# A tabled schedule for a chunked RWKV-7 scan: token operations on single scan steps, folded weights and mixes, one drain iteration fewer

**Profiler page.** The page is one execution under the profiler, slowest core; times in us unless marked ns, Lnnn a source line. Parts: engine busy times, 40 slices in busy tenths (PEclk is TensorE's granted clock), DMA queues, the critical chain, the costliest instruction groups (busy, mean ns, idle before and its releaser), DMA issues.

```text
span 1340.8 us, 18152 instructions
## 1 busy us (share of the span) xinstructions
PE 1109.0 (83%) x4819; PEld 568.4 (42%) x4819; DVE 980.0 (73%) x2368; ACT 707.1 (53%) x1087; POOL 614.5 (46%) x869
## 2 busy tenths in 40 slices
PE   3576767988988987988888987898889888889896
PEld 1233334444444444444444444444344444444332
DVE  2367786879798786979688895979688797967311
ACT  1534455556565545656365555656365665634454
POOL 0145454455555554555455453555455554555200
PEclk9867688899999998999899998999899999999998
DMA  2000000000000000000000000000000000000000
GB/s 105 0 9 1 16 0 17 1 17 1 24 1 24 1 12 14 8 16 0 24 0 23 1 8 16 0 24 0 24 0 8 16 16 0 1 16 17 0 8 16
DMA packets 7442, 16.35 MB, mean 12 GB/s; under 512 B 956, under 2 KB 956, under 8 KB 7240
## 3 DMA queue, kind: packets, MB, share of 16 engines
q1 hardware_dynamic: 7368, 15.58, 3.4%
HBM read 11.38 MB, written 4.19 MB: 12 GB/s over the span
## 4 chain that ended last, share of the span: by engine, by line
PE 38%; DVE 37%; issue 18%; ACT 4%; DMA 1%; DVEq 1%; SPq 0%; POOL 0%; ACTq 0%; POOLq 0%
DVE state L903 7%; PE sa_ps L365 7%; DVE upd L899 6%; PE fin_a L542 5%; PE pre_b L312 4%; PE pre_a L312 3%; PE mid_ps L312 3%; DVE s_a L889 3%; PE vb_ps L312 3%; DVE kv L877 2%; PE fin_b L542 2%; PE mid_ps L496 2%; PE fin_a L312 2%; DVE y L1051 2%; PE pre_a L424 1%
## 5 line engine op out<-in xcount | busy, mean ns | idle before, releaser
L1099 POOL TENSOR_TENSOR plus_kv<-state,kv 128x128 f32<-128x128 f32 x512 | 284.4, 555 | 575.7 <-DVE state L903 537.9
L365 PE MATMUL sa_ps<-s_a,con 128*128 128x128 f32 x1024 | 240.9, 319 | 150.9 <-DVE s_a L889 144.6
L365 PEld LDWEIGHTS sa_ps<-s_a,con 128*128 128x128 f32 x1024 | 181.2, 202 | 431.1 <-DVE s_a L889 374.1
L899 DVE TENSOR_TENSOR upd<-sa_ps,b_t 128x128 f32<-128x128 f32 x512 | 145.3, 284 | 168.9 <-PE sa_ps L365 168.2
L1092 POOL TENSOR_TENSOR s_r<-state,r_t 128x256 f32<-128x256 f32 x256 | 217.8, 851 | 1.0 <-DVE state L903 1.0
L903 DVE TENSOR_TENSOR state<-upd,plus_kv 128x128 f32<-128x128 f32 x512 | 153.6, 300 | 17.7
L889 DVE TENSOR_TENSOR s_a<-state,a_t 128x128 f32<-128x128 f32 x512 | 149.7, 292 | 19.0 <-DVE state L903 1.3
L542 PE MATMUL fin_b<-h_e,mat 128*128 128x512 f32 x256 | 131.1, 610 | 11.7 <-ACT pick L777 11.0
L542 PE MATMUL fin_a<-h_e,mat 128*128 128x512 f32 x256 | 122.1, 593 | 0.0
L345 PE MATMUL vb_ps<-con,val_rep 128*128 128x128 f32 x512 | 84.6, 291 | 13.9 <-ACT val_rep L597 7.7
L877 DVE TENSOR_TENSOR kv<-vb_ps,k_t 128x512 f32<-128x512 f32 x128 | 87.5, 684 | 1.8 <-PE vb_ps L345 1.6
(11 more groups left out here) (191 smaller groups left out, 2050.9 us busy)
## 6 DMA issues: line engine op xcount, KB each, us to landing
x_in<-xT SPq DMA_DIRECT2D x16, 256.0 KB, 2.7
x_res<-xT SPq DMA_DIRECT2D x16, 256.0 KB, 2.8
outT<-res SPq DMA_DIRECT2D x16, 256.0 KB, 2.0
mat<-mats SPq DMA_DIRECT2D x1, 2306.0 KB
con<-consts SPq DMA_DIRECT2D x1, 584.0 KB, 3.5
hid<-b SPq DMA_DIRECT2D x3, 8.0 KB
vec<-vecs SPq DMA_DIRECT2D x1, 11.5 KB, 3.5
```

The lines of the kernel that those rows point to most:

```text
L365: mm(sa_ps[:, 0:STATE], k("sum8"), s_a[:], start=True, stop=True).then_inc(s["sa"], 1)
L899: tt(ib(upd[:]), ib(sa_ps[:, 0:STATE]), over_i(b_t[c.slot][:, t * B:(t + 1) * B]), ALU.mult).then_inc(s["upd"], 1)
L1099: tt(plus_kv[:, (t % 2) * STATE:(t % 2 + 1) * STATE], st(t), kv[:, at:at + STATE], ALU.add).then_inc(s["plus_kv"], 1)
```

**Timings so far.**

- time, median of 3 runs: 1334.06 us (1333.65 to 1337.86)
- profiled execution: 1342.32 us, span 1340.8 us
- TensorE busy: 1109.0 us (83%), 4819 instructions
- VectorE busy: 980.0 us (73%), 2368 instructions
- ScalarE busy: 707.1 us (53%)
- GpSimd busy: 614.5 us (46%)
- mean granted TensorE clock: 0.939
- chain that ended last: TensorE 38%, VectorE 37%, issue 18%, ScalarE 4%
- first and last state of the scan start at: 69.9 us, 1248.6 us

**Reference program.**

```python
x0 = layernorm(x)                                   # first norm, then ln_pre gives x1
x1 = ln(x0, ln_pre);  xn = ln(x1, ln_attn)
dx = shift(xn) - xn                                 # shift: the token before, zeros first
xr, xw, xk, xv, xa, xg = (xn + dx * m for m in (x_r, x_w, x_k, x_v, x_a, x_g))
r, k, v = xr @ W_r, xk @ W_k, xv @ W_v
w_log = -softplus(-(w0 + tanh(xw @ w1) @ w2)) - 0.5
a = sigmoid(a0 + xa @ a1 @ a2);  g = sigmoid(xg @ g1) @ g2
kk = normalize_heads(k * k_k);   k = k * (1 + (a - 1) * k_a)
for t in range(T):                                  # per batch row and head (16 heads of 8)
    sa = einsum('bhij,bhj->bhi', state, -kk[t])
    state = state * decay[t] + sa * (kk * a)[t] + v[t] * k[t]
    o[t] = einsum('bhij,bhj->bhi', state, r[t])
o = groupnorm(o) * gn_w + gn_b + (r * k * r_k).sum_heads * v
x2 = x1 + (o * g) @ W_o;  xf = ln(x2, ln_ffn)
kf = xf + (shift(xf) - xf) * ffn_x_k
x3 = x + x2 + square(relu(kf @ W_ffn1)) @ W_ffn2
h = layernorm(x3);  e = argmax(h @ W_router)        # 4 experts, one per token
y = gelu(h @ W1[e] + b1[e]) @ Wo + bo + h
out = x3 + layernorm(y) * ln_gamma + ln_beta
```

**Change tried.**

- All `yield` positions are replaced by one table, `AT`. Its numbers are steps from the start of the scan of the operation's own chunk: -32 to -1 lie in the iteration before, 32 to 63 and 64 to 95 in the two after. The step within the iteration is the number modulo 32. There is no c+2 and no c-3 any more: the pipeline runs iterations -1 to 17 in place of 0 to 18 behind a straight-line fill.
- The two low-rank mixes (`mix_w`, `mix_a`) are no longer formed on VectorE: `(xn + dx * x_w) @ w1` becomes `xn @ (w1 - x_w * w1) + past @ (x_w * w1)`, two accumulating matmuls of 128 columns of weights in place of two of 64.
- The FFN mix folds into scale and bias of ScalarE's affine, which now writes two tensors; VectorE adds them in one operation (before: a subtraction and a multiply-add).
- `r_k` is folded into the `sum8v` matrix and `rkb` moves to GpSimd; `dec` moves to ScalarE; the clamp of the key's norm goes into the operation that applies it; `gxh` reads PSUM itself, so ScalarE's copy `o_sb` goes, as do `x1_keep` and `lvar`.
- The Wo product and the last norm use `fin_b`, not `mid_ps` and `vb_ps`. The spreads of k and v come one step later on each engine.
- ScalarE loads a function table where the next operation needs another one, not at fixed steps.

```diff
-MOE_STEPS = (19, 20, 21, 22, 22, 23, 24, 24, 25, 25, 26, 27, 28, 28, 29, 29)
+AT = {
+    "c0": -32, "sq0": -31, "j0": -31, "rs0": -30, "x_in": -24, "xh0": -24, "x1": -23, "c1": -20, "sq1": -20,
+    "j1": -19, "rs1": -18, "xh1": -17, "xn": -16, "wa": -16, "dx": -15, "mix_k": -15, "th_w": -15, "k": -15,
+    "key": -15, "mix_v": -14, "w2": -14, "th_d": -14, "val_tm": -13, "mix_g": -13, "v": -12, "kks": -12,
+    "rk": -12, "mix_r": -11, "k2": -11, "val": -10, "cum": -10, "p": -10, "g1": -9, "kk": -9, "a_t": -8,
+    "val_sb": -7, "kki": -7, "r": -6, "k_t": -6, "rkb": -5, "rkb_ps": -4, "r_t": -3, "b_t": -3, "rec": -2,
+    "bonus": -2, "th_g": -1, "g2": -1, "gate": 0, "bonus_b": 15, "x_res": 30, "gsq": 35, "gj": 36, "grs": 38,
+    "gxh": 38, "gaff": 38, "gg": 39, "wo": 41, "x2": 42, "fc": 44, "x2x": 45, "fsq": 45, "fj": 45, "frs": 46,
+    "fxh": 48, "xf": 48, "kf": 49, "f1": (50, 53, 54, 56), "hid": (50, 53, 55, 56), "f2": (56, 57, 57, 57),
+    "y1": 58, "ec": 58, "ej": 59, "h": 61, "router": 61, "esq": 62, "ers": 62, "best": 62, "onehot": 63,
+    "masks": 63, "h_e": (64, 65, 66, 69), "pick": 65, "pick_sb": 65,
+    "moe": (66, 67, 69, 69, 70, 70, 71, 71, 72, 72, 73, 74, 78, 78, 79, 81), "y1b": 67,
+    "act": (70, 72, 75, 81), "mo": (79, 80, 84, 85), "lsq": 85, "y2": 86, "lj": 87, "lrs": 87, "lxh": 89,
+    "res": 90, "store": 95,
+}
+FIRST, LAST = -1, CHUNKS + 1
...
+        def pipeline(eng, work, scan_step=None):
+            def iteration(c):
                 for t in range(STEPS):
+                    def others():
+                        for skew in range(-FIRST, CHUNKS - LAST - 2, -1):
+                            if (c + skew).has():
+                                work(c + skew, t - skew * STEPS)
+                    if scan_step:
+                        scan_step(c, t, others)
+                    else:
+                        others()
...
-                mm(pre_a[0:DW, :], w("w1", 0, DW), mix["w"][:], start=True, stop=True).then_inc(s["w1"], 1)
-                mm(pre_a[DW:2 * DW, :], w("a1", 0, DW), mix["a"][:], start=True, stop=True).then_inc(s["a1"], 1)
+                    mm(pre_a[:], w("w1"), xn[c.slot][:, B:B + COLS], start=True, stop=False)
+                    mm(pre_a[:], wa_past[:], xn[c.slot][:, 0:COLS], start=False, stop=True).then_inc(s["wa"], 1)
...
+            def tables(name):
+                if loaded[0] != name:
+                    nc.scalar.preload_act_table_set(name)
+                    loaded[0] = name
...
-                ts(dec_bt[:], dec_bt[:], 0.5, 0.5, ALU.mult, ALU.add).then_inc(s["dec"], 1)
+                    f(dec_bt[:], dec_bt[:], ACT.Identity, bias=half_col[:], scale=0.5).then_inc(s["dec"], 1)
-                ts(lv_p[:], pre_b[:], 1e-24, None, ALU.max).then_inc(s["nrm"], 1)
...
-                stt(kk[:], key[:], v("k_k"), rs_p[:], ALU.mult, ALU.mult).then_inc(s["kk"], 1)
+                    stt(kk[:], rs_p[:], 1e12, key[:], ALU.min, ALU.mult).then_inc(s["kk"], 1)
-                stt(rkb[:], rec[:], v("r_k"), k2[:], ALU.mult, ALU.mult).then_inc(s["rkb"], 1)      # VectorE
+                    tt(rkb[:], rec[:], k2[:], ALU.mult).then_inc(s["rkb"], 1)                          # GpSimd
...
-                f(xf[c.slot][:, B:B + COLS], y_m[:], ACT.Identity, bias=v("ln_ffn_b"),
-                  scale=v("ln_ffn_w")).then_inc(s["xf"], 1)
+                    f(xf_past[:, B:B + COLS], y_m[:], ACT.Identity, bias=past_b[:], scale=past_w[:]).then_inc(s["xf_past"], 1)
+                    f(xf_now[:], y_m[:], ACT.Identity, bias=now_b[:], scale=now_w[:]).then_inc(s["xf_now"], 1)
-                tt(y_m[:], xf[c.slot][:, 0:COLS], now, ALU.subtract).then_inc(s["fdx"], 1)
-                stt(kf[:], y_m[:], v("ffn_x_k"), now, ALU.mult, ALU.add).then_inc(s["kf"], 1)
+                    tt(kf[:], xf_now[:], xf_past[:, 0:COLS], ALU.add).then_inc(s["kf"], 1)
...
-                tt(y_m[:], o_sb[:], rs_m[:], ALU.mult).then_inc(s["gxh"], 1)
+                    tt(y_m[:], o_ps[:], rs_m[:], ALU.mult).then_inc(s["gxh"], 1)
```

More of the change, by code:

```diff
@@ L258, in pipeline @@
                     iteration(Chunk(first, n))
-            for c in range(LOOP_START + RING * loops, CHUNKS + 3):
+            for c in range(LOOP_START + RING * loops, LAST + 1):
                 iteration(Chunk(0, c))
-            finish()
-        last_pre = CHUNKS - 1
         @block.sync
         def _(sp):
[L268 to L304, removed]
@@ new lines, in _ @@
+            pe.wait_ge(s["consts_in"], 32)
+            pe.wait_ge(s["w_in"], 64)
+            pe.wait_ge(s["consts_ready"], CONSTS)
+            for j in range(J):
+                last = nc.tensor.transpose(fin_a[:, j * C:(j + 1) * C], w("Wo", j), k("ident"))
+            last.then_inc(s["wo_turned"], 1)
+            mm(fin_b[:, 0:1], k("center"), v("bo"), start=True, stop=True, skip_group_check=True)
+            mm(fin_b[:, 1:2], w("g2"), half_col[:], start=False, stop=True,
+               skip_group_check=True).then_inc(s["bo_c"], 1)
@@ new lines, in _ @@
+            pe.wait_ge(s["wo_sb"], 1)
+            for j in range(J):
+                last = mm(fin_a[:, j * C:(j + 1) * C], wo_turned[:, j * C:(j + 1) * C], k("center"),
+                          start=(j == 0), stop=True, skip_group_check=True)
+            last.then_inc(s["wo_c"], 1)
+            pe.wait_ge(s["wo_sb"], 4)
+            nc.tensor.transpose(fin_b[:, 0:C], w("W_v"), k("ident")).then_inc(s["wv_turned"], 1)
+            pe.wait_ge(s["wv_sb"], 1)
+            mm(fin_b[:, C:2 * C], val_scan[:], k("center8"), start=True, stop=True,
+               skip_group_check=True).then_inc(s["wv_c"], 1)
@@ new lines, in scan_step, with work @@
+                others()
+            def work(c, at):
+                if at == AT["c0"]:
+                    pe.wait_ge(s["x_in"], c.count(16, 16))
+                    if c.has(1):
+                        pe.wait_ge(s["bonus"], (c + -1).count())
+                    one(pre_a[:], k("center"), x_in[c.slot][:], "c0")
+                if at == AT["j0"]:
+                    pe.wait_ge(s["sq0"], c.count())
+                    if c.has(1):
+                        pe.wait_ge(s["gate"], (c + -1).count())
+                    one(pre_b[:], k("mean"), sq_p[:], "j0")
+                if at == AT["c1"]:
+                    pe.wait_ge(s["x1"], c.count())
+                    one(pre_a[:], k("center"), x1[c.slot][:], "c1")
+                if at == AT["j1"]:
+                    pe.wait_ge(s["sq1"], c.count())
+                    pe.wait_ge(s["ln0"], c.count())
+                    one(pre_b[:], k("mean"), sq_p[:], "j1")
+                if at == AT["wa"]:
+                    pe.wait_ge(s["xn"], c.count())
+                    pe.wait_ge(s["xh1"], c.count())
+                    mm(pre_a[:], w("w1"), xn[c.slot][:, B:B + COLS], start=True, stop=False)
+                    mm(pre_a[:], wa_past[:], xn[c.slot][:, 0:COLS], start=False, stop=True).then_inc(s["wa"], 1)
+                if at == AT["k"]:
+                    pe.wait_ge(s["mix_k"], c.count())
+                    pe.wait_ge(s["ln1"], c.count())
+                    one(pre_b[:], w("W_k"), mix["k"][:], "k")
+                if at == AT["w2"]:
+                    pe.wait_ge(s["th_w"], c.count())
+                    pe.wait_ge(s["low_a"], c.count())
+                    pe.wait_ge(s["key"], c.count())
+                    one(pre_a[:], w("w2_a2")[0:DW, :], th_w, "w2")
+                    one(pre_b[:], w("w2_a2")[DW:2 * DW, :], low_a, "a2")
+                if at == AT["v"]:
+                    pe.wait_ge(s["mix_v"], c.count())
+                    pe.wait_ge(s["th_d"], c.count())
+                    for n in range(QUARTERS):
+                        last = mm(pre_a[:, n * C:(n + 1) * C], mix["v"][:, n * QCOLS:(n + 1) * QCOLS], val_scan[:],
+                                  start=(n == 0), stop=True, skip_group_check=True)
+                    last.then_inc(s["v"], 1)
+                if at == AT["kks"]:
+                    pe.wait_ge(s["sqk"], c.count())
+                    pe.wait_ge(s["th_a"], c.count())
+                    one(pre_b[:], k("sum8"), sq_p[:], "kks")
+                if at == AT["val"]:
+                    pe.wait_ge(s["val_tm"], c.count())
+                    one(pre_a[:], w("W_v"), mix["v"][:], "val_mm")
+                if at == AT["r"]:
+                    pe.wait_ge(s["mix_r"], c.count())
+                    pe.wait_ge(s["val"], c.count())
+                    one(pre_a[:], w("W_r"), mix["r"][:], "r")
+                if at == AT["g1"]:
+                    pe.wait_ge(s["mix_g"], c.count())
+                    pe.wait_ge(s["lnk"], c.count())
+                    one(pre_b[:], w("g1"), mix["g"][:], "g1")
+                if at == AT["g2"]:
+                    pe.wait_ge(s["th_g"], c.count())
+                    one(pre_b[:], w("g2"), th_g[:], "g2")
+                if at == AT["rkb_ps"]:
+                    pe.wait_ge(s["rkb"], c.count())
```

(161 more changed lines are left out.)

1122 lines of the change are left out of this document (440 added, 682 removed).

**Outcome.** Faster: a run takes 4.3% less time than it did.

| | before | changed |
|---|---|---|
| time, median | 1335.96 us (4 runs, 1333.65 to 1338.52) | 1279.24 us (4 runs, 1276.92 to 1281.18) |
| ratio, 95% interval | | 0.9574 (0.9547 to 0.9602) |
| first `s_a` starts at | 68.1 us | 62.3 us |
| first `s_a` to last state (16 chunks) | 1180.5 us | 1135.9 us |
| last state to the end | 92.2 us | 79.3 us |

The kernel is faster by 56.7 us, 4.3%. In the profiled executions the spans differ by 63.3 us: 5.8 in the fill (up to the first `s_a`), 44.6 in the scan, 12.9 in the drain. These parts add up to more than 56.7 us because the profiled execution of the kernel before took 1342.32 us, 6.4 us over its median, while that of the changed kernel (1279.26 us) lies on its median.

The account below looks back on a forecast made before the run. The scan was taken to set the time, neither VectorE nor TensorE being full. From 1334 us, 53 us for the scan and 12 us for the drain came off, giving 1269 us, between 1234 and 1310.

Parts of the forecast that it names:

- 53 us for the scan: Scan, 16 chunks: six operations fewer on VectorE and less waiting save 3.3 us a chunk, 53 us in all.
- 12 us for the drain: Drain, 92 us: one iteration fewer takes out twelve FFN and Wo matmuls, about 10 us, 12 with the waits around them.
- left the fill as it is: Fill, before the scan: stays as it is, no saving counted.
- an operation on an occupied step costs time, and on an empty step almost nothing: Scan: token operations crowd some steps; on 182 of 512 VectorE only waits for the sa matmul, 10.5 us a chunk.
- the scan would save only 3.3 us of the 7 to 10 us a chunk: Scan: VectorE alone would save about 7 to 10 us a chunk; with TensorE losing no work, 3.3 us was taken.
- the loss to TensorE: Scan steps with three 512-column matmuls, 0.86 us each, or masks or spreads beside them, end later than VectorE wants.
- its way to the other side: Steps 16 to 26: late TensorE and ScalarE cost 1 to 2 us a chunk over savings, about 1350 us; slower 0.07.
- a third of TensorE's idle time in the scan would go: Scan: TensorE idles only 11 us a chunk, of which a third was expected to go.

**Why the prediction was right, and where its picture was not.**

The prediction was 1269 us within 1234 to 1310; the time is 1279.24 us, 56.7 us faster than before where 65 were forecast. It summed 53 us for the scan and 12 us for the drain, and left the fill as it is. The traces have 44.6, 12.9 and 5.8 us (63.3 us between the two profiled executions).

**Main cause: fewer VectorE operations in the scan's occupied steps.** The scan is a closed loop of four operations per step, with the token operations in its gaps. Six VectorE operations of 512 columns are gone from steps that they shared with other work; five of the six steps got shorter when these alone were taken off. Taking them off the old kernel, with the old placement kept, gave 1304.2 us (31.9 us off). Putting six operations of 512 columns (0.92 us each; the old ones took 0.68 to 0.94) back into the changed kernel, on the steps that held the old ones, gave 1340.3 us (61.0 us more), no faster than the kernel before. So the gain hangs on these operations; what the rest of the change brings is eaten up by a wait that the change brings too.

**How large the parts are.** In the changed kernel ScalarE's `th_a` shares a buffer with `dx` and waits for VectorE's last mix; with `th_a` in a buffer of its own the kernel takes 1231.0 us, and with the six operations put back into that one 1273.3 us. Read from there, new placement, drain and fill bring 63 us, the operations 42 us, and the wait takes 48 us back: 57 us. With the six operations in, the wait costs 67 us (1340.3 against 1273.3 us). That the forecast came to 10 us from the time is therefore in part luck: the change brings 105 us where 65 were forecast, and a wait that the forecast did not have takes 48 us back. Without it the time is 1231 us, below the stated range.

**That an operation on an occupied step costs time, and on an empty step almost nothing:** right. The prediction read VectorE's 182 waits for the `sa` matmul, 0.92 us each, as room for an operation. The six operations of 0.92 us on occupied steps cost 0.64 us each, or 0.44 us with the wait at step 21 removed; four of 0.93 us on empty steps cost 0.15 us each (1288.6 against 1279.2 us). One case goes the other way: with `dec` taken off step 18 of the old kernel, the step stayed at 2.1 us: VectorE then waits 0.56 us there for the `sa` matmul.

**That the scan would save only 3.3 us of the 7 to 10 us a chunk that VectorE alone would give:** the mean was about right (44.6 us in 16 chunks, 2.8 us each), but not how it comes about. The four chunks ahead of which the program loop branches back save 6.4 us each, the twelve others 1.5 us. Against their neighbours, the four took 5.9 us longer before and take 1.1 us longer now, so 19 us of the scan's saving lie at the branch, which the prediction did not have. With the six operations taken off the old kernel they took 5.3 us longer; in every kernel with the new schedule it is 0.5 to 1.3 us. So this part goes with the schedule; what in it does it was not tried.

The prediction laid the loss to TensorE: steps with three matmuls of 512 columns, or with masks or spreads beside them, would end late. That happens. It shows in the next step, since these matmuls stand ahead of its `sa`: behind the three matmuls and the spread of step 18 VectorE waits 0.57 us at step 19, and it waits 0.40 and 0.20 us at steps 16 and 18, where before it waited for nothing: 1.2 us a chunk. Two other losses are larger.

The first, which the prediction did not have, is step 21, 5.78 us (before: 3.40). The matmul `kks` was put on step 20; through the shared buffer it depends on the mix `mix_r`, put on step 21 of VectorE. TensorE stood idle for 2 us and then ran two matmuls ahead of the scan's own, for which VectorE waited 3.24 us:

```profile
602.53 1.10 PE L281 MATMUL pre_b<-sq_p,con 128*128 128x512 f32 x2 [1.98 <-ACT dx L615]
...
604.74 0.29 DVE L817 TENSOR_TENSOR upd<-sa_ps,b_t 128x128 f32<-128x128 f32 x1 [3.24 <-PE sa_ps L333]
```

With a buffer of its own for `th_a`, so that nothing there waits for the mix, step 21 takes 2.83 us and the kernel 1231.0 us. The wait costs 48.2 us, 3.0 us a chunk, nearly as much as the whole gain. The prediction named in-order waits at the crowded steps 16 to 26 only as its way to the other side, at 1 to 2 us a chunk over what is saved, and for another reason: late matmuls and two more table loads an iteration. The table loads rose from 76 to 101, 1.28 us each; what they cost no run separates.

The second is step 0. It is of the kind that the prediction named, masks that come late, but made longer by the clock. In chunks without the branch step 0 takes 3.6 us on average (chunks 5, 7, 9, 11 and 13), before 1.85. The masks of the experts now stand there, and VectorE waits for them; TensorE makes them behind a matmul pair (`pre_b<-th_g`) that runs at the lower clock:

```profile
555.20 1.92 PE L281 MATMUL pre_b<-th_g,mat 128*128 128x512 f32 x2
...
558.01 0.69 DVE L943 TENSOR_TENSOR h_e<-fin_b,h 128x512 f32<-128x512 bf16 x1 [1.29 <-PE fin_b L464]
...
559.39 0.29 DVE L817 TENSOR_TENSOR upd<-sa_ps,b_t 128x128 f32<-128x128 f32 x1 [0.69 <-PE sa_ps L333]
```

The steps 0 and 1 together take 5.2 us in these chunks, before 3.8, so 1.4 us a chunk are lost here. No run takes this loss away: with the own buffer step 0 is as long.

**That a third of TensorE's idle time in the scan would go:** right in size, 175 to 124 us (29%). It was not a limit, though: with `th_a` in its own buffer the scan of 1089 us has 998 us of TensorE work in it, 91 us idle.

```profile
61.50:1150.90 1089.40, 998.08 (x4580) 544.37 (x4580) 855.07 (x2196) 678.74 (x1019) 619.80 (x872) 0.95 0.04 11
```

**That the drain would lose about 12 us:** right, 12.9 us. In all five kernels with the new schedule it takes 78 to 80 us and in both with the old one 92 us, whatever VectorE had to do. TensorE's busy time in it went from 74.4 to 62.7 us: the matmuls that now run inside the scan. It would be shorter still at full clock; these two rows of its chain are eight instructions of the same size each, the first eight mostly at half the granted clock (0.58 in that stretch, 1.00 in the second; the mean in the drain is 0.87):

```profile
1248.40 6.26 PE fin_b L486 x8
1254.88 3.44 PE fin_a L486 x8
```

**That the fill would stay:** missed by 5.8 us. With only the six operations taken off the old kernel, the first `s_a` started 2.6 us earlier (65.5 us); but with six put back into the changed kernel it still started at 62.3 us. So the new order brings the 5.8 us with as many VectorE operations, and which part of it does was not tried.

What stays open: how much of the 63 us that placement, drain and fill bring without the wait (1336 to 1273 us with as many VectorE operations) comes from placing each operation, beyond the 12.9 us of the drain and the 5.8 us of the fill. By subtraction it is about 44 us. The traces put 27 us of the scan's saving there into the four chunks with the loop's branch; no kernel isolates it.

**What to carry to other kernels.**

Where token work fills the gaps of a serial loop, an operation costs what its place makes it cost, so measure each step of the loop by the distance between the loop's own records, and look first at the longest step, not at the busiest engine. When operations are placed by a table, follow the waits for shared buffers too, not only those for data: one operation placed a step ahead of what frees its buffer cost 48 us of 1279. If a busy engine seems to set the limit, see first whether its idle time lies in one place: here 29.6 us of TensorE's 124 us lay ahead of one matmul. And compare the steps chunk by chunk before taking their mean: here four chunks of sixteen made more than half of the scan's saving.

**What the runs showed of the hardware that was not expected.**

**GpSimd holds VectorE up.** In these traces the scan's operations on VectorE with two tensors in SBUF (`state` and `s_a`) do not end before a GpSimd operation that was running when they started. In the changed kernel the state's operation ahead of step 28 is the one that meets `rkb` (`mix_k<-rec,k`):

```profile
619.31 1.27 POOL L1012 TENSOR_TENSOR mix_k<-rec,k 128x512 f32<-128x512 f32 x1
...
619.94 0.79 DVE L821 TENSOR_TENSOR state<-upd,plus_kv 128x128 f32<-128x128 f32 x1
```

Its mean over chunks 4 to 14 is 0.79 us at this step, against 0.29 us at most others, so the operation moved off VectorE costs the scan 0.5 us a chunk again. The same shows at other steps: in the changed kernel 76 of the scan's `state` and `s_a` operations started while one of GpSimd ran, and each ended 0.14 to 0.16 us after it. Over the whole run the 512 `state` operations took 170.3 us, before 153.6:

```profile
L821 DVE TENSOR_TENSOR state<-upd,plus_kv 128x128 f32<-128x128 f32 x512 | 170.3, 333 | 17.7
```

The Trainium skill says in "SBUF — State Buffer", "Summary: rules for kernel authors", that where the VectorE operation has two SBUF inputs and the GpSimd one reads SBUF, the later of the two blocks until the first finishes. The trace agrees: the state's operation, started 0.63 us after GpSimd's, ended 0.15 us after it.

**The loop's branch.** Where the loop of the program branches back (four times), the kernel before stands still: VectorE for 3.8 us, TensorE and GpSimd for 5.1 us each, and TensorE's granted clock is at its lower level, 1.2 GHz, for some microseconds after. The chain of waits and the window behind it at the start of such a chunk:

```profile
502.20 3.86 issue
...
506.83 0.80 PE sa_ps L365 x2
507.62 1.71 PE pre_b L312 x2
...
506.00:513.00 7.00, 6.17 (x14) 3.63 (x15) 3.06 (x9) 1.82 (x4) 2.50 (x5) 0.51 0.01 2
```

A pair of 512 columns took 1.71 us there, against 0.86 us at full clock. The kernel before has two such matmuls on each of steps 0 and 1, and these chunks took 5.9 us more than their neighbours (79.6 against 73.7 us), nearly all of it in steps 0 and 1 (5.8 and 3.7 us against 1.9 each). In the changed kernel VectorE's pause is 2.77 us and the chunks differ by 1.1 us. TensorE has the masks to make meanwhile, and step 0 is long there without the branch too. Why the pause is shorter was not tried.

```profile
482.85 2.77 issue
```

**The clock falls inside a busy scan.** The changed kernel also has the lower clock at the start of chunks without the branch:

```profile
555.00:562.00 7.00, 6.53 (x27) 4.04 (x27) 4.13 (x13) 1.81 (x3) 1.91 (x4) 0.59 0.00 0
```

Ahead of this TensorE was busy for 1.48 of 3.6 us (551.0 to 554.6). The matmuls `pre_b<-th_g`, which stand there in every chunk, take 0.99 us on average, before 0.63. The stall at step 21 had a like effect in some chunks: step 21 takes 5.9 to 6.7 us in seven of them and 5.0 us in six. The window after it in one of the seven has a clock of 0.72. Where six more VectorE operations made the stall longer the mean clock of the run was 0.908, against 0.945 with the same operations and no stall.

```profile
530.00:536.00 6.00, 6.00 (x14) 2.80 (x13) 3.08 (x6) 5.87 (x10) 3.43 (x3) 0.72 0.00 0
```
